# A routed-expert kernel: the first block list after five batches instead of six, and another order of work at the end of the flow stage

### What does this kernel compute?

```python
def _L0_cond_ref(y, zX, zY, zR, dx, dy):
    ...
    du_dt = zX[:, :, None] * lap_x + zY[:, :, None] * lap_y + zR[:, :, None] * y * (1.0 - y)
    return du_dt
def _L0_ffn_ref(hidden_states, router_weight, gate_up_proj, gate_up_proj_bias, down_proj, down_proj_bias):
    ...
    logits = x @ router_weight
    top_vals, top_idx = jax.lax.top_k(logits, K)
    scores = jax.nn.softmax(top_vals, axis=-1)
    w = jnp.zeros((T, E), x.dtype).at[jnp.arange(T)[:, None], top_idx].set(scores)
    gu = jnp.einsum('th,ehf->tef', x, gate_up_proj) + gate_up_proj_bias
    ...
    act = (up + 1.0) * glu
    down = jnp.einsum('tei,eih->teh', act, down_proj) + down_proj_bias
    out = jnp.einsum('te,teh->th', w, down)
x = x + _L0_ffn_ref(_L0_cond_ref(x, condB_zX[:, None], condB_zY[:, None], condB_zR[:, None], 1, 1), ...)
x = x + _L1_ffn_ref(_L1_cond_ref(x, L1_cond_W1, L1_cond_b1, L1_cond_v, itok_B_0_2), ...)
```

### What does the change do?

`CUT` becomes 5, so that `FIRST_NB` is 32 and the late list has 39 blocks. The count of rows by expert (`COUNT`) is no longer read in `first_blocks` and behind the last batch, but at the head of `slots_of(4)` and `slots_of(7)`. `split` moves within DVE's step and `ranks(6)`, `ranks(7)`, `rows_low(0)`, `best_two(7)` and the odds of the softmax (`odds`, line 1323 before) change places. The scratch of the lists gets the size of the longer list.

```diff
-    CUT = B - 2
+    CUT = B - 3
...
             straight(B, 2, step_a)
             transposed(B - 1, 1, 0)
-            a.wait_ge(odds_step, 1)
-            a.activation(odds[:, 1], odds[:, 0], ACT.Exp).then_inc(odds_ready, 1)
...
             rows_rounded(0)
+            a.wait_ge(odds_step, 1)
+            a.activation(odds[:, 1], odds[:, 0], ACT.Exp).then_inc(odds_ready, 1)
...
             straight(B, 2, step_a)
-            ranks(B - 2)
             u_transposed(B - 1)
             route(B - 1)
-            ranks(B - 1)
+            ranks(B - 2)
...
                 if g < STEPS:
                     gate_up(g, 0)
+                if g == 0:
+                    ranks(B - 1)
                 if g + 1 < STEPS:
                     rows_transposed(g + 1)
...
                 if n >= 3:
                     slots_of(n - 2)
+                if n == B - 1:
+                    split(n)
                 dve.wait_ge(pair_psum, 2 * n + 2)
...
+                if n >= 2:
+                    split(n - 1)
                 dve.wait_ge(pair_read, n + 1)
                 dve.wait_ge(lap_ready, 2 * n + 2)
...
-                if n == CUT + 1:
+                if n == B - 1:
                     first_blocks()
                 if n >= 2:
-                    split(n - 1)
                     best_two(n - 1)
...
             def slots_of(n):
                 dve.wait_ge(ranks_psum, n + 1)
+                if n in (CUT - 1, B - 1):
+                    then(dve.tensor_copy(ends_of(COUNT), total_bank[n % 2]))
...
             def first_blocks():
                 dve.memset(ends_of(ONE), 1.0)
-                dve.wait_ge(ranks_psum, CUT)
-                then(dve.tensor_copy(ends_of(COUNT), total_bank[(CUT - 1) % 2]))
                 rounded_down(0, FULL)
...
             slots_of(B - 2)
-            best_two(B - 1)
-            slots_of(B - 1)
-            then(dve.tensor_copy(ends_of(COUNT), total_bank[(B - 1) % 2]))
-            split(B - 1)
-
-            dve.wait_ge(top_ready, B)
-            dve.tensor_tensor(odds[:, 0], top[:, :, 1], top[:, :, 0], ALU.subtract).then_inc(odds_step, 1)
...
+            rows_low(0)
+            best_two(B - 1)
+            slots_of(B - 1)
+            dve.wait_ge(top_ready, B)
+            dve.tensor_tensor(odds[:, 0], top[:, :, 1], top[:, :, 0], ALU.subtract).then_inc(odds_step, 1)
             dve.wait_ge(gu_bias_loaded, 16)
-            rows_low(0)
```

More of the change, by code:

```diff
@@ L161, in adaln_ffn_kernel @@
             blk_f = sb("blk_f", [P, NB])
-            blk_past = sb("blk_past", [P, FIRST_NB, E])
-            blk_at = sb("blk_at", [P, FIRST_NB])
+            blk_past = sb("blk_past", [P, LATE_NB, E])
+            blk_at = sb("blk_at", [P, LATE_NB])
             pad_row = sb("pad_row", [P, W])
@@ L882, in ranks @@
                 pe.wait_ge(so_far_ready, n + 1)
-                if n == CUT - 1 or n == B - 1:
+                if n in (CUT - 1, B - 1):
                     pe.matmul(total_bank[n % 2], ones_b[:], so_far[:, n % 2, :, TB], start=True, stop=True)
@@ L1241, in best_two @@
                     dve.tensor_copy(chosen_by[:, (n + 1) % 2, :, 0], so_far[:, n % 2, :, TB]).then_inc(carried, 1)
+            COUNT, PADDED, END, ONE, JUMP, FULL, TAKEN, AT, ROOM, BIG = range(10)
+            ends_of = lambda i: ends[:, i, :]
             def slots_of(n):
                 dve.wait_ge(ranks_psum, n + 1)
+                if n in (CUT - 1, B - 1):
+                    then(dve.tensor_copy(ends_of(COUNT), total_bank[n % 2]))
                 then(dve.tensor_tensor(placed[:], pick[:],
@@ L1249, in slots_of @@
                 dve.tensor_copy(slots[:, n], slots_f[:]).then_inc(slots_set, 1)
-            COUNT, PADDED, END, ONE, JUMP, FULL, TAKEN, AT, ROOM, BIG = range(10)
-            ends_of = lambda i: ends[:, i, :]
             def rounded_down(plus, into):
@@ L1267, in first_blocks @@
                 then(dve.tensor_tensor_scan(ends_of(END), ends_of(ONE), ends_of(PADDED), 0.0, ALU.mult, ALU.add))
-                then(dve.tensor_tensor(blk_past[:], blk_f[:, 0:FIRST_NB].unsqueeze(2).broadcast_to([P, FIRST_NB, E]),
+                then(dve.tensor_tensor(blk_past[:, 0:FIRST_NB], blk_f[:, 0:FIRST_NB].unsqueeze(2).broadcast_to([P, FIRST_NB, E]),
                                        ends_of(END).unsqueeze(1).broadcast_to([P, FIRST_NB, E]), ALU.is_ge))
-                then(dve.tensor_reduce(blk_at[:], blk_past[:], AX.X, ALU.add))
-                then(dve.tensor_scalar(block_is[:, 0:FIRST_NB], blk_at[:], float(E - 1), None, ALU.min))
+                then(dve.tensor_reduce(blk_at[:, 0:FIRST_NB], blk_past[:, 0:FIRST_NB], AX.X, ALU.add))
+                then(dve.tensor_scalar(block_is[:, 0:FIRST_NB], blk_at[:, 0:FIRST_NB], float(E - 1), None, ALU.min))
                 dve.tensor_copy(block_expert[:, 0:FIRST_NB], block_is[0:1, 0:FIRST_NB]).then_inc(experts_ready, 1)
[L1273 to L1277, removed]
+                then(dve.tensor_tensor(blk_past[:, 0:FIRST_NB], blk_past[:, 0:FIRST_NB],
+                                       ends_of(JUMP).unsqueeze(1).broadcast_to([P, FIRST_NB, E]), ALU.mult))
+                then(dve.tensor_reduce(blk_at[:, 0:FIRST_NB], blk_past[:, 0:FIRST_NB], AX.X, ALU.add))
+                then(dve.tensor_tensor(blk_at[:, 0:FIRST_NB], blk_at[:, 0:FIRST_NB], blk_f[:, 0:FIRST_NB], ALU.add))
+                dve.tensor_copy(block_row[:, 0:FIRST_NB], blk_at[0:1, 0:FIRST_NB]).then_inc(addresses_ready, 1)
                 then(dve.tensor_tensor(ends_of(ROOM), ends_of(FULL), ends_of(END), ALU.subtract))
```

### What did one profiled run look like?

How to read it: one execution, slowest core, us unless ns; L and a number is a source line. 1 busy time by engine, 2 the same in 40 slices (tenths; PEclk the granted TensorE clock), 3 DMA queues, 4 the chain that set the end, 5 groups by cost and what they waited for, 6 DMA issues and landing times. The chain is left out here.

```text
span 470.5 us, 8320 instructions
## 1 busy us (share of the span) xinstructions
PE 365.5 (78%) x2222; PEld 303.8 (65%) x2222; DVE 342.7 (73%) x845; ACT 212.0 (45%) x364; POOL 166.7 (35%) x186
## 2 busy tenths in 40 slices
PE   0968768542999889999899999998179849788771
PEld 0857657531777778777687888886145437778660
DVE  5677997755577778777777778886399944787882
ACT  3624444210333334333343344444056537689872
POOL 4035777767323433333333333444400005012121
PEclk9979997755799999999999999999759978799987
DMA  6986523335434423333333223211499300023536
GB/s 208 364 276 218 212 97 107 108 110 188 129 118 118 118 92 93 95 93 92 94 93 93 85 89 92 66 52 50 163 387 351 128 1 0 1 45 51 86 53 126
DMA packets 41325, 58.13 MB, mean 124 GB/s; under 512 B 6462, under 2 KB 30914, under 8 KB 41154
## 3 DMA queue, kind: packets, MB, share of 16 engines
q1 hardware_dynamic: 31106, 36.62, 24.8%
q0 software_dynamic: 10176, 20.98, 15.2%
HBM read 31.15 MB, written 27.34 MB: 124 GB/s over the span
## 5 line engine op out<-in xcount | busy, mean ns | idle before, releaser
L594 POOL DMA_INDIRECT y_rows<-outs,slot_dst x71 | 70.1, 987 | 138.4 <-ACT outs L692 125.9
L574 POOL DMA_INDIRECT regions<-flow,slots x64 | 68.0, 1062 | 46.6 <-DVE slots L1249 28.6
L913 PE MATMUL gu_banks<-gu_hi,rowT_hi 128*128 x142 | 60.1, 423 | 1.6 <-DVE rowT_lo L1328 1.6
L1340 DVE TENSOR_TENSOR gu_sum<-gu_banks,gu_bias 128x512 f32<-128x512 f32 x71 | 48.3, 687 | 16.2 <-PE gu_banks L913 3.6
L913 PE MATMUL gu_banks<-gu_lo,rowT_hi 128*128 x142 | 56.9, 400 | 0.0
L913 PE MATMUL gu_banks<-gu_hi,rowT_lo 128*128 x142 | 56.6, 399 | 0.0
L1328 DVE TENSOR_TENSOR rowT_lo<-bank,rowT_hi 128x512 fp32r<-128x512 f32 (+1 forms) x37 | 24.8, 670 | 35.0 <-ACT rowT_hi L674 35.0
L679 ACT ACTIVATE gelu<-gu_sum 128x512 f32<-128x512 f32 (+1 forms) x37 | 22.8, 615 | 59.1 <-DVE gu_sum L1348 59.1
L684 ACT ACTIVATE actT_hi<-bank 128x512 fp32r<-128x512 f32 (+1 forms) x37 | 21.5, 581 | 42.5 <-PE bank L943 42.5
L913 PE MATMUL bank<-dn_hi,actT_hi 128*128 x142 | 39.9, 281 | 0.0
L913 PE MATMUL bank<-dn_lo,actT_hi 128*128 x142 | 39.7, 280 | 0.0
(11 more groups left out here) (314 smaller groups left out, 964.0 us busy)
## 6 DMA issues: line engine op xcount, KB each, us to landing
rows<-regions SPq DMA_DIRECT2D x71, 136.0 KB, 2.1
picks<-y_rows SPq DMA_DIRECT2D x16, 512.0 KB, 7.5
X<-in_x SPq DMA_DIRECT2D x8, 512.0 KB, 7.2
gu_lo<-in_L_ffn_gate_up_proj SPq DMA_DIRECT2D x8, 512.0 KB, 7.6
out<-X SPq DMA_DIRECT2D x7, 512.0 KB, 6.7
out<-ffn_sum POOLq DMA_DIRECT2D x7, 512.0 KB, 5.6
dn_lo<-in_L_ffn_down_proj SPq DMA_DIRECT2D x8, 256.0 KB, 7.9
gu_bias<-_L_ffn_gate_up_proj_bias SPq DMA_DIRECT2D x1, 2048.0 KB, 10.7
```

The lines of the kernel that those rows point to most:

```text
L574: pool.indirect_dma_start(out=regions, out_offset=bass.IndirectOffsetOnAxis(ap=slots[:, n, c, t:t + 1], axis=0), in_=flow[:, n % FS, t, :] ...
L594: pool.indirect_dma_start(out=y_rows, out_offset=bass.IndirectOffsetOnAxis(ap=slot_dst[:, m:m + 1], axis=0), in_=outs[:, m % UNROLL, :], i ...
L913: mm = pe.matmul(acc, left[:, cols], right[:, ds(expert), part, :].rearrange("p e f -> p (e f)"), start=(not begun and part == 0 and left ...
L1340: dve.tensor_tensor(gu_sum[:, :, i * I:(i + 1) * I].unsqueeze(1), gu_banks[:, 2 * (g % 2) + i].rearrange("p (o i two) -> p o two i", o=1, ...
```

### How long did it take before?

| | |
|---|---|
| median of 3 runs | 470.6 us (469.38 to 470.79) |
| profiled execution | 472.21 us, of which the span from the first to the last instruction is 470.5 us |
| mean granted clock of PE | 0.903 of full speed |
| busy share of the span | PE 78%, PE's weight loads 65%, DVE 73%, ACT 45%, POOL 35% |
| 57.0 to 66.8 us (a batch of the flow stage) | PE 7.11 us busy, DVE 9.35, POOL 7.67 |
| 89.8 to 102.1 us | PE 3.26 us busy, DVE 10.48, POOL 8.36; granted clock 0.60 |
| 102.1 to 117.0 us | PE 5.31 us busy, DVE 5.89, POOL 11.52; granted clock 0.50 |
| 117.0 to 131.0 us | PE 13.11 us busy, DVE 7.45; granted clock 0.79 |
| 131.0 to 326.0 us (expert stage) | PE 182.00 us busy, DVE 148.45; granted clock 1.00 |
| 335.0 to 470.5 us (the last part) | see the rows of DVE and ACT in the chain: DVE's line 1466 alone is 6% of the span |

### What did the forecast say?

DVE sets the flow stage's pace, then a serial hand-over delays the expert stage, where PE is the bound. A first product 16.55 us earlier, less 1.0 for the inserted routing, gives 15.5: 470.6 to 455.1 us, range 451.5 to 460.

### What happened to the run time?

The kernel now needs 2.8% less time.

The changed kernel takes 456.89 us (median of 4 runs, 455.72 to 458.76) against 470.25 us for the kernel before, timed beside it: a ratio of 0.972 (95% interval 0.969 to 0.976), 13.4 us less. 455.1 was forecast, with a range of 451.5 to 460. The profiled execution was the longest of the four, 458.76 us with a span of 457.0.

The account below looks back on a forecast made before the run.

Parts of the forecast that it names:

- Step 1: Flow stage on DVE: splits go into waits, so batch 7's third pass starts at 87.61, a gain of 2.15 us.
- The tie: Batch 7's copy into `flow` ends about 80.95; DVE's first pass wants it at 81.0; taken as no cost.
- Step 2: Hand-over: first list takes 4.5 us instead of 5.00, no split behind it; ranks of batch 6 at 95.94 instead of 100.37.
- Step 3: PE's entry into the expert stage: transposes at 97.73, first product at 100.39 instead of 116.94, a gain of 16.55 us.
- first rival: Row loads or batch 4's scatters set the expert stage's start: 456.9, up to 459; row loads' chance 0.10.
- the row: Profile row on POOL's scatters: one beside a split took 1.79 us, another 0.96; by it the margin is 0.7, not 1.5.
- Step 4: First expert step: batch 7's routing now stands inside it, second `rows_low` at 105.8 instead of 104.8, costing 1.0 us.
- the second: Rival: the inserted routing in the first expert step is not hidden, 1.6 us more than taken: 456.7; chance 0.07.
- the expert stage has its old length: Sign in the profile after: the expert stage's length is unchanged; over 2 us longer refutes that the start carries the end.
- third: Rival: PE at full clock from the first expert product on, up to 2.8 us saved: 452.3; chance 0.06.
- sixth rival: PE's clock stays lower into the expert stage; with five further steps the time is 481; chance 0.04.
- fourth rival: POOL's backlog of scatters reaches the result buffers in the expert stage: half the gain, 463; chance 0.02.

Follow-up runs that it names:

- second pair: Kernels before and after profiled again on one chip, no edit: spans of 469.2 and 455.2 us; the kernel after took 457.04 us.
- splits back: Kernel after with the splits of weights back behind batch 7's third pass, the list and `slots_of(6)`: first product 6.35 us later.
- tile of 32 bytes: Kernel after with an unused tile of 32 bytes ahead of `rows`, moving the expert stage's tiles: 455.86 us, a ratio of 0.967 to before.
- Order alone: Kernel after with `CUT = B - 2`, so the first list has six batches again and the new order stays: 7.65 us less than before.
- ranks first: Kernel after with PE's ranks of batch 6 ahead of the transposes and routing of batch 7 again: 11.3 us faster than before.
- shorter hand-over: Kernel after with the 32-byte tile, list addresses first, block 1's rows loaded on ACT's queue, register reads behind the row transposes: 456.35 us.
- rows-last: Kernel after with batch 7's routing and odds ahead of `rows_low(0)`, and its ranks right behind those of batch 6: 459.53 us.
- kernel after (again): The changed kernel run again without edit, on one chip with the kernel before: 457.04 us.

### Why was the prediction right, step by step?

- **Step 1, the splits.** Right: a gain of 1.72 us at batch 7's third pass where 2.15 was forecast. The size is in part luck. In the second pair the third pass came at 87.70, near the forecast of 87.61, but before had it at 88.63, a gain of 0.93: there batch 6 did not wait for PE's sums (granted clock 1.00 from 74 to 79 us), and the wait of 1.99 that the prediction filled stood at a clock of 0.55. The waits of the third pass were as long in all, 6.6 us, but they were five and lay elsewhere. The tie that was taken as no cost cost the 0.35 us wait for ACT's copy. With the splits back the product is 6.35 us later.
- **Step 2, the list and the ranks.** Right: list and routing took as long as worked out, and the ranks stand 0.31 us behind the forecast of 95.94, less than the 0.43 that the third pass brought along.
- **Step 3, the entry of PE.** 98.08 against 97.73. Of these 0.35 us, 0.31 came with the later ranks. The margin of 0.1 us was none: the rows landed just as the register reads ended. That is the first rival's mechanism, priced at 1.8 us, at its edge: it cost some 0.04 us here (a wait of 1.56 against 1.52 for the reads alone) and 0.16 with the tile of 32 bytes (1.68). The second load began at 95.19, 0.3 ahead of the time worked out; if its landing ended the wait, it took some 2.9 us instead of 2.1. By the letter of the prediction's own sign, a product that waits for the landing of rows, step 3 would be refuted; by its size it stands, narrowly. "Order alone" shows the mechanism at full size. The 1.79 us for the register reads, put behind the start of the ranks, was right as a sum (0.27 of ranks and 1.52 of reads), but it is not a fixed price: 0 behind queued matmuls (ranks first), 0 in a wait (shorter hand-over).
- **The scatters.** From 48 to 78 us of the trace after, the six scatters that began while DVE ran a 128x1024 operation of two SBUF inputs took 1.29 to 1.97 us, all others 0.96; small ones of two such inputs (128x8, 128x64) stretched none. One split, and two scatters on POOL's queue:

```profile
55.49 1.22 DVE L1205 TENSOR_TENSOR gu_lo<-gu_lo,gu_hi 128x1024 fp32r<-128x1024 f32 x1
```

```profile
54.98 0.96 POOL L574 DMA_INDIRECT regions<-flow,slots  x1 [0.30 <-issue]
56.24 1.29 POOL L574 DMA_INDIRECT regions<-flow,slots  x1 [0.30 <-issue]
```

  So the row was right, and what the Trainium skill says of the probes (SBUF — State Buffer, section "Who interferes with whom") does not hold for these scatters. It cost nothing: the addresses decided, as forecast.
- **Step 4, the inserted routing.** Forecast 1.0, with the second `rowT_lo` 5.4 us behind the product; it came 5.0 behind. Over the first copies the costs are 16.28 - 15.65 = 0.63 us here and 0.82 in the second pair.
- **The sum.** 15.5 was forecast at the head of the expert stage; 15.65 and 14.66 were measured in the two pairs. The closeness of the first is in part luck: the 16.55 of step 3 was counted from a first product at 116.94, the latest of the five executions with that order (the other four: 115.50 to 116.47), while the changed kernel's product came as worked out, 100.66 and 100.32 against 100.39. The time alone does not choose: 456.89 lies nearer to the first rival (456.9) and the second (456.7) than to 455.1. The rows do: with the first the product would stand at about 102.2, with the second the second `rowT_lo` 7.0 us behind it.
- **The step that failed** is the one without a term: "the expert stage has its old length". It grew by 1.24 us here and by 1.59 in the second pair, within the 2 us that I had named as the limit and outside of my sum. Of the 1.59, 0.91 fell into the steps up to copy 7 and 0.68 behind. The second part is the pace of PE: with the tile of 32 bytes the stretch from copy 7 to the last takes 154.95 us instead of 155.44 (154.76 before). Of the first part, 0.35 is step 4 of the stage, which took 6.97 us against 6.62; but in the first profile of before it took 6.96, so the change did not make it longer. And 0.32 is step 1 of the stage (from the first copy to the second), 6.95 us against 6.63; it took 6.25 and 6.24 in the splits-back and rows-last kernels, which enter later. PE waits there for `actT_lo`, 1.34 us in the kernel after and 0.51 in the rows-last kernel, and that wait comes from DVE. First DVE and POOL in the kernel after (again), then the same operations of DVE in the rows-last kernel:

```profile
116.45 0.96 POOL L574 DMA_INDIRECT regions<-flow,slots  x1 [0.30 <-ACT outs L688]
...
117.04 0.34 DVE L1261 TENSOR_SCALAR ends_i<-ends 128x8 int32<-128x8 f32 x1
...
117.72 0.96 POOL L574 DMA_INDIRECT regions<-flow,slots  x1 [0.31 <-issue]
...
119.06 0.69 DVE L1337 TENSOR_TENSOR gu_sum<-gu_banks,gu_bias 128x512 f32<-128x512 f32 x1 [1.26 <-PE gu_banks L910]
```

```profile
120.20 0.17 DVE L1260 TENSOR_SCALAR ends_i<-ends 128x8 int32<-128x8 f32 x1
...
121.55 0.69 DVE L1336 TENSOR_TENSOR gu_sum<-gu_banks,gu_bias 128x512 f32<-128x512 f32 x1 [0.77 <-DVE ends L1263]
```

  An operation of the late list is 0.17 us longer and the idle time ahead of the sum 0.49 (the product of PE that is named there was through at about 116.9): 0.66 of the 0.71 us between the two steps. POOL still sends the last rows of the flow stage there, which in the rows-last kernel are sent by then. The five executions whose product comes by 100.7 all show both, and 6.80 to 6.96 us for this step; no other does. So an early entry puts the late list beside POOL's last scatters. That their collision is the cause fits all rows, but no run here takes the scatters away. It ate some of each gain: the products of "ranks first" and "rows last" are 3.95 and 3.58 us later than that of the kernel after (again), their last copies 3.15 and 2.46, and their gains over before only 2.5 and 2.3 us smaller.
- The clock (third and sixth rival) came up 1.1 us sooner behind the first product than before in the first pair and at the same distance, 5.2 us, in the second. POOL's backlog (fourth rival) did not use up the result buffers; what may have come of it in step 1 of the stage is told above.

### What carries over to other kernels?

When a stage starts on the later of two arms (data that lands, an engine that gets there), shortening one arm may bring nothing and both together much: look at what each arm would do without the other before pricing either. Read the hand-over in more than one execution of the kernel before: its first product moved by 1.4 us between executions of one order. Put short weight preparation where the engine waits anyway, and register reads behind queued matmuls or into a wait. And when a list or buffer changes its size, look at the pace of later stages at the same clock: the tiles behind it have moved.

### What did the runs show of the hardware?

- TensorE's steps at a granted clock of 1.00 took 5.29 to 5.36 us with the same instructions, and moving the expert tiles by 32 bytes changed them from 5.36 to 5.30 in one kernel and not in another.
- Reading two registers held PE up for 1.5 to 1.8 us behind short work and for nothing behind 16 queued matmuls.
- Scatters of 0.96 us took 1.29 to 1.97 when they began beside a 128x1024 operation of DVE with two SBUF inputs.
- The last stage took 138.74 and 140.34 us in two executions of one kernel, more than most of the differences above.
